# Five Householder steps in a round, in thirteen rounds, and a placing of q ahead of the first scores

**Profiler page.** One profiled execution on the slowest core, in us unless ns is written; L12 is line 12 of the kernel. 1 busy time (PEld: TensorE's weight loads), 2 busy tenths in 40 slices (PEclk: granted clock), 3 DMA queues, 4 the chain that ended last, 5 costly groups with the idle time before them and its releaser, 6 DMA issues.

```text
span 1920.5 us, 35133 instructions
## 1 busy us (share of the span) xinstructions
PE 1690.9 (88%) x14072; PEld 1450.5 (76%) x14072; DVE 1045.7 (54%) x2215; ACT 866.8 (45%) x1692; POOL 291.3 (15%) x673
## 2 busy tenths in 40 slices
PE   5987888888888878798888998999998699999999
PEld 4746666676676767677777777777777599999998
DVE  2246656575576576555666765656766434342323
ACT  1154445534544554355554454555445444343332
POOL 2022333334344333300000000000000000000000
PEclk9687999889888988999999989999999899999999
DMA  9200000000010110000001020000001160110001
GB/s 238 87 2 9 8 8 2 8 7 8 1 33 15 36 35 7 8 1 8 8 8 33 25 72 2 20 21 21 21 21 53 31 191 10 44 38 12 17 29 31
DMA packets 40878, 59.00 MB, mean 31 GB/s; under 512 B 5000, under 2 KB 34595, under 8 KB 40720
## 3 DMA queue, kind: packets, MB, share of 16 engines
q1 hardware_dynamic: 40720, 56.77, 10.5%
HBM read 48.88 MB, written 7.48 MB: 29 GB/s over the span
## 4 chain that ended last, share of the span: by engine, by line
PE 62%; DVE 21%; ACT 9%; issue 6%; POOL 1%; DMA 1%; SPq 0%; POOLq 0%; DVEq 0%; ACTq 0%
PE bank L443 22%; PE bank L771 14%; PE bank L745 4%; ACT pT L1378 4%; DVE mx L1756 4%; PE bank L647 3%; PE bank L462 3%; PE bank L716 3%; PE bank L682 2%; DVE inv L1762 2%; PE bank L430 2%; PE bank L701 2%; DVE o_lo L1777 2%; DVE g_lo L1805 1%; DVE o_sb L1774 1%
## 5 line engine op out<-in xcount | busy, mean ns | idle before, releaser
L1805 DVE TENSOR_TENSOR g_lo<-gf,g_hi 128x512 fp32r<-128x512 f32 (+1 forms) x240 | 155.5, 657 | 309.8 <-ACT gf L1392 309.7
L1392 ACT ACTIVATE g_hi<-bank 128x512 fp32r<-128x512 f32 (+1 forms) x240 | 133.6, 557 | 362.5 <-PE bank L443 362.5
L1756 DVE TENSOR_REDUCE mx<-bank 128x2 f32<-128x512 f32 x384 | 243.7, 681 | 51.6 <-PE bank L682 51.6
L1378 ACT ACTIVATE pT<-bank 128x512 f32<-128x512 f32 x384 | 197.2, 616 | 50.3 <-PE bank L701 49.7
L1143 POOL TENSOR_TENSOR rstd<-var_eps,mhalf 128x2 f32<-128x2 f32 x48 | 37.8, 788 | 914.4 <-DVE var_eps L1714 914.4
L771 PE MATMUL bank<-w_hi,g_hi 128*128 128x288 f32 x576 | 174.2, 302 | 0.0
L771 PE MATMUL bank<-w_lo,g_hi 128*128 128x288 f32 x576 | 174.1, 302 | 0.0
L771 PE MATMUL bank<-w_hi,g_lo 128*128 128x288 f32 x576 | 173.7, 302 | 0.0
L1361 ACT ACTIVATE stack_q<-bank 119x512 fp32r<-119x512 f32 x96 | 57.2, 596 | 216.5 <-PE bank L647 216.4
L443 PE MATMUL bank<-h_hi,w_hi 128*128 128x256 f32 x432 | 137.8, 319 | 1.9 <-DVE h_c L1737 1.9
L1392 ACT ACTIVATE gf<-bank 128x512 f32<-128x512 f32 (+1 forms) x240 | 132.9, 554 | 0.0
(11 more groups left out here) (319 smaller groups left out, 4689.3 us busy)
## 6 DMA issues: line engine op xcount, KB each, us to landing
gates<-gate_rows SPq DMA_DIRECT2D x72, 144.0 KB, 3.1
w_raw<-in_L_cond_w SPq DMA_DIRECT2D x3, 1296.0 KB
w_raw<-in_L_cond_w SPq DMA_DIRECT2D x3, 1152.0 KB
x_raw<-in_L_cond_w SPq DMA_DIRECT2D x2, 1296.0 KB
x<-in_x SPq DMA_DIRECT2D x1, 2304.0 KB, 17.2
x_raw<-in_L_cond_w SPq DMA_DIRECT2D x2, 1152.0 KB
out_x<-x SPq DMA_DIRECT2D x8, 288.0 KB, 2.5
wrot<-in_L_cond_W SPq DMA_DIRECT2D x1, 2268.0 KB
```

The costliest lines, as they stand in the source:

```text
L1378: nc.scalar.activation(pT[:, g % 2, h % HG, :], d.t[:, :], ACT.Exp, scale=SCALE).then_inc(d.drained, 1)
L1392: last = nc.scalar.activation(dst[:, 2 * k:2 * k + n, :].rearrange("p m s -> p (m s)"), d.t[:, 0:n * S], ACT.Gelu_apprx_tanh)
L1756: v.tensor_reduce(mx[:, hd, p, :], d.t[:, :].rearrange("p (j s) -> p j s", j=TT), AX.X, ALU.max, negate=True)\
L1805: v.tensor_tensor(lo, f, f32(hi), ALU.subtract).then_inc(g_ready, 1)
```

**Starting point.**

| what | value |
|---|---|
| time, median of 3 runs | 1909.04 us (1902.68 to 1916.56) |
| the profiled execution: time, span | 1922.27 us, 1920.5 us |
| mean granted TensorE clock | 0.937 |
| TensorE busy | 1690.9 us (88%) |
| VectorE, ScalarE, GpSimd busy | 1045.7, 866.8, 291.3 us |
| chain that ended last: PE, DVE, ACT | 62%, 21%, 9% of the span |
| round 10 (four steps) | 62.9 us |
| rounds 11, 12 (the basis) | 60.0, 52.7 us |
| round 13 (nothing at the places) | 50.5 us |

**Task.**

```python
# layers 0, 1, 3: attention and MLP, each with modulate(norm(x)) and a gate
scores = einsum('blhd,bmhd->bhlm', q * scale, k); attn = softmax(scores)
# layer 2, the rotation
v = silu(cond) @ W.T + b                 # 2016 entries for each sample
A = zeros((B, 64, 64)).at[:, iu, ju].set(v).at[:, ju, iu].set(-v)
R = expm(A)                              # applied in the basis given by P (288 x 64)
```

**Change tried.** A round has five places instead of six (`HOOKS`), so the 64 steps take rounds 0 to 12. The basis starts at slot 64, the last place of round 12, with two pieces at each of six places, and ends in round 13. Place 1 moves behind scores 4 and 5, place 4 behind the last `attend`, and place 5 is gone. `put(t, 1)` moves ahead of `scores(t, 0)`, and ScalarE copies it ahead of the step at place 0. VectorE and ScalarE have their parts at matching spots.

```diff
@@ -45,8 +45,8 @@
 N_EARLY_CONSTS = 9
 N_POOL_CONSTS = 37
 ROT_LAG = 14
-HOOKS = 6
-WY_SLOT = 11 * HOOKS
+HOOKS = 5
+WY_SLOT = RD
 EXP_ROUND = 3
 EXP_HOOKS = (0, 2, 4)
 V_PARTS = 4
@@ -404,7 +404,7 @@
             k = slot if 0 <= slot < RD else None
             j = 3 * (r - EXP_ROUND) + EXP_HOOKS.index(i) if i in EXP_HOOKS and r >= EXP_ROUND else None
             j = j if j is not None and j < 8 + MAX_SQ else None
-            w = slot - WY_SLOT if 0 <= slot - WY_SLOT < 12 else None
+            w = range(2 * (slot - WY_SLOT), 2 * (slot - WY_SLOT) + 2) if 0 <= slot - WY_SLOT < 6 else ()
             return k, j, w
 
         def entries(r, i):
@@ -616,8 +616,8 @@
                     householder(k)
                 if j is not None:
                     exponential(j)
-                if w is not None:
-                    basis(w)
+                for i_ in w:
+                    basis(i_)
 
             def ln_transposes(u, w):
                 pe.wait_ge(xn_ready[w], u + 1)
@@ -845,16 +845,15 @@
                 if t is not None:
                     put(t, 0)
                     put(t, 4)
+                    put(t, 1)
                     scores(t, 0)
                     scores(t, 1)
                     beside(r, 0)
-                    put(t, 1)
                     put(t, 5)
                     put(t, 2)
                     by_feature(t, 2)
                     scores(t, 2)
                     scores(t, 3)
-                    beside(r, 1)
                 if m is not None:
                     ln_transposes(m, 1)
                 if t is not None:
@@ -863,6 +862,7 @@
                     put(t, 7)
                     scores(t, 4)
                     scores(t, 5)
+                    beside(r, 1)
                 if m is not None:
                     if m >= 2 * NB:
                         gate(m)
@@ -904,8 +904,8 @@
                     rotate(rot, "z")
                 if t is not None:
                     attend(t, 2)
+                    attend(t, 3)
                     beside(r, 4)
-                    attend(t, 3)
                 if n is not None:
                     by_feature(n, 0)
                 if rot is not None:
@@ -916,7 +916,6 @@
                     by_feature(n, 1)
                     values(n)
                 if t is not None:
-                    beside(r, 5)
                     spread_sums(t)
                 if mlp and r < NU:
                     layer_fc2(m, 1)
@@ -1229,7 +1228,7 @@
                     householder(k)
                 if j is not None:
                     exponential(j)
-                if w == 0:
+                if 0 in w:
                     householder_vectors()
 
             for r in range(0, NU + 1):
@@ -1424,16 +1423,17 @@
                 if t is not None:
                     stacked(t, 0)
                     stacked(t, 4)
+                    stacked(t, 1)
                     beside(r, 0)
-                    for k in (1, 5, 2):
+                    for k in (5, 2):
                         stacked(t, k)
                     qk_high(t, 2)
-                    beside(r, 1)
                 if m is not None:
                     modulate(m, 1)
                 if t is not None:
                     for k in (6, 3, 7):
                         stacked(t, k)
+                    beside(r, 1)
                 if r in (NB + 1, 2 * NB + 1):
                     high_w2(layer_of(r), w2_hi, w2_raw)
                 if mlp:
@@ -1477,13 +1477,11 @@
                 if rot is not None:
                     rotate(rot, "z")
                 if t is not None:
+                    copy_o(t, 1)
                     beside(r, 4)
-                    copy_o(t, 1)
                 if n is not None:
                     qk_high(n, 0)
                     qk_high(n, 1)
-                if t is not None:
-                    beside(r, 5)
                 if r == 0:
                     high_with_bias("w1", 0, w1_hi, w1_raw, w1_c_raw, p_tmp)
                     high_w2(0, w2_hi, w2_raw)
@@ -1881,20 +1879,19 @@
                 if m is not None:
                     split_h(m, 1)
                 if t is not None:
-                    beside(r, 1)
                     maxima(t, 4)
                     maxima(t, 5)
+                    beside(r, 1)
                 if m is not None and m >= 2 * NB:
                     route(m)
                 if mlp:
                     layer_split_g(m, 0)
                 if t is not None:
+                    maxima(t, 6)
                     beside_late(r, 1)
-                    maxima(t, 6)
+                    maxima(t, 7)
                 if mlp:
                     layer_split_g(m, 1)
-                if t is not None:
-                    maxima(t, 7)
                 if r in (NB + 1, 2 * NB + 1):
                     low_w2(layer_of(r), w2_lo, w2_raw, w2_hi, b2_r[0])
                 if n is not None and r >= 0:
@@ -1935,13 +1932,10 @@
                     low(n, 1)
                     copy_v(n)
                 if t is not None:
-                    beside(r, 5)
                     normalise(t, 0)
                     normalise(t, 1)
                 if mlp and r < NU:
                     gated(m, 1, 1, "fc2_1", tmp[0])
-                if t is not None:
-                    beside_late(r, 5)
                 if mlp and r < NU:
                     residual(m, 1, ("fc2_0", "fc2_1"), (tmp[2], tmp[0]))
                     dve.wait_ge(x_new[1], m + 1)
```

**Estimate beforehand.** TensorE, busy 88%, was taken to bound the thirteen rounds with steps. Terms of -27, -7, -14, +10 and +1 us made -37 us; two thirds kept, -24 us, gave 1885 us, range 1866 to 1906 us.

**After the run.** Change in run time: +0.58%.

The kernel after took 1924.79 us (median of 20 runs, 1913.4 to 1930.26) and the kernel before 1913.24 us (20 runs, 1902.68 to 1921.31). The ratio is 1.0058, with a 95% interval of 1.0041 to 1.0075: slower by about 11 us. The profiled execution of the kernel after has a span of 1926.4 us and a mean granted clock of 0.932, against 1920.5 us and 0.937 before.

The account below looks back on a forecast made before the run.

Parts of the forecast that it names:

- Moving places 1 and 4: TensorE's waits for a Householder step's row: -27 us at place 1 in eleven rounds, -7 us at place 4.
- the discount: On the sum of -37 us: part of removed waits usually returns at the next bank or buffer; two thirds kept, -24 us.
- Place 4, 0.6 of 1.7 us: Place 4 behind the last attend: TensorE waits there for ScalarE's exponentials instead, so 0.6 of 1.72 us counts, -7 us.
- The placing of q ahead of the scores: Scores' wait for the copy of q: most of 0.8 us a round goes, in 24 rounds -14 us.
- The number of steps stays 64, so their matmuls cost the same.: Householder steps on TensorE: 64 before and after, so their matmuls cost the same; no term in the sum.
- The basis in pairs: Twelve basis pieces, two to a place: each pair should cost about 1.7 us of wait, for six pairs +10 us.
- The wait for the vectors: TensorE's 5.3 us wait stays, as the vectors' making begins only right before TensorE asks for them: +1 us.
- The strongest way to the other side: Steps stretch two more rounds, VectorE's order holds scores and maxima, pairs wait 3 us each: 1920 us, no chance given.

**Why the prediction was wrong.**

I forecast 1885 us and faster; it was 1925 us and slower. The main cause is the price of five places in a round, which the prediction set at about 11 us and which measured 27 to 28 us: half of it for the basis in pairs, half for the nine steps that moved into rounds 11 and 12, a term that the prediction put at nothing. On the other side I summed 48 us of gains, 34 for the moves and 14 for the placing of q. The 14 us did not come, and of the 34 there came 23.

- **Moving places 1 and 4: -34 us, or -23 after the discount.** I took the waits for a step's row as gone, 27 us at place 1 and 7 us at place 4. With these moves alone the kernel took 1888.7 us against 1911.7, -23 us. So the size after the discount was right by luck: two thirds was a guess that I laid on the costs as well, and the mechanism was not the one I had. The waits of 2.54 and 1.72 us that I read as one round's stand in two rounds that follow each other, and over the span TensorE waited for the row 19 times, not twice in each of eleven rounds. I looked at the row's wait of 2.5 us and not at what VectorE does behind the take-off: there it makes `qk_lo` (what is left of q and k beside their high part), which TensorE needs for the placing it now comes to earlier. TensorE's waits for the row went from 40.3 to 6.1 us over the span, those for `qk_lo` from 6.4 to 27.0 us, and all waits together only from 222 to 212 us. The gain came partly from shorter idle time and more from the clock: in round 7 it rose from 0.87 to 0.92, and 2.8 of the 4.4 us by which the round shrank are busy time of the same 512 matmuls. With `qk_lo` made ahead of the take-off the changed kernel fell from 1925 to 1884 us, which shows that the order on VectorE held back a further 41 us; its waits fell by 9 us and TensorE's busy time by 35 us. What makes the granted clock rise so much there stays open. The moves also set VectorE's last maxima ahead of a split of the feed-forward in every round, and what that does alone was not measured.
- **Place 4, 0.6 of 1.7 us.** I counted only 0.6 us of each wait as gain there. That TensorE would meet the exponentials instead was right: its waits for `pT` went from 10.8 us to 27.4 us over the span with the moves alone.
- **The placing of q ahead of the scores: -14 us.** The scores were to wait no more for ScalarE's copy of q. Their waits did fall from 20.1 to 8.7 us. But the norm's transposes, which follow, then waited for `xn` (13.9 to 26.6 us). Put back in the changed kernel, the time was 1917.7 us; added to the moved places, it went from 1888.7 to 1894.3 us. The step that failed here is the one that took a wait away at one engine's queue without asking which input the next instruction has.
- **"The number of steps stays 64, so their matmuls cost the same."** The matmuls do, the steps do not. In both pairs of kernels that differ by five or six places, with moves and placing equal, rounds 0 to 10 are only 1.2 and 3.4 us longer with all 64 steps than with 55 (790.3 against 789.1, 781.0 against 777.6 us), which is less than the 15 us that two traces of equal work differed by. The step that left a round was at place 5: with it TensorE waited 9.7 us for `o_lo` over the span (moves alone), without it 20.6 us (the changed kernel with the placing put back). So the place filled time that was lost anyway, as far as these waits tell. In rounds 11 and 12 the nine steps and the first pair are dear: 122.1 against 109.7 us, and 118.9 against 110.2. With the pairs taken apart, five places still cost 13 us by the ratios. Most of that is the clock again: of the 12.4 us that 122.1 is above 109.7, 8.6 are busy time, at a clock of 0.90 against 0.97. With `qk_lo` made ahead of the take-off the same steps and pieces took 113.6 us at a clock of 0.97, so in these traces 8.4 of the 12.4 us went with the order on VectorE. The same swap with six places in a round was not run.
- **The basis in pairs: +10 us.** I priced the wait inside each of six pairs at 1.7 us and nothing else. The waits were sized well in sum, 8.6 us in round 13, though not one by one: 0.6 to 3.7 us where I had 1.7, and the 0.9 us that I went by was a wait of the scores and not of a second piece. What was left out is the clock: round 13 had a granted clock of 0.85 where the same round with nothing at the places had 1.00, and took 69.3 us. With the second pieces later in the same round it took 52.0 us at a clock of 1.00, with 8.5 us less busy time for the same 446 matmuls, and the kernel 1909.0 us. With nothing but the pairs added, the kernel before went to 1923.7 us. So the term is 13 to 14 us in the time and 17 us in the trace of that round.
- **The wait for the vectors, 5.3 us and +1.** I let TensorE's wait for the Householder vectors stay. It fell to 1.3 us. Before, GpSimd came to them only at 812.11 us, behind the power of the next round's norm; after, it starts 0.07 us after the last take-off ends, at 889.97 us. This missed by 5 us in the kernel's favour.

Together, from the ratios: -23 for the moves, +7 for the placing, +13 for the steps in two more rounds and +14 for the pairs are +11 us, what was measured. The strongest way to the other side that I named, pairs that wait and steps that stretch two more rounds, ending at 1920 us, was much like what came. It had no chance of its own: within 1% of the time before, where both 1920 us and the measured ratio lie, had 34%.

**What to carry to other kernels.**

When a wait is taken off a queue, look up the next two or three instructions of that queue and where their inputs stand in the other engines' programs; here the next input stood right behind the one awaited, and swapping the two on VectorE was worth 41 us. The sum of the waits is not the price: compare busy time and granted clock of equal work too. Here busy time held half of what the pairs cost their round, and 35 of the 45 us between the traces with and without the swap on VectorE. Before slots of side work are merged, find out which slot is free: here the one beside a wait that stayed cost next to nothing, and the nine steps that moved out of it into two other rounds cost 13 us. Pieces that hand a result to and fro between engines cost 13 to 14 us here when they stood back to back on the engine that bounds the kernel; apart, the round with them took 52.0 us against 50.2 without.

**What the runs showed of the hardware.**

Small gaps cost more than their length, through TensorE's clock: without 8.6 us of waits a round of the same 446 matmuls was 17.3 us shorter. Stretches of the round with pairs, in the kernel after:

```profile
900.00:911.20 11.20, 11.13 (x86) 10.85 (x84) 9.06 (x20) 1.34 (x3) 0.00 (x0) 1.00 0.01 2
911.20:920.00 8.80, 4.78 (x30) 4.34 (x29) 4.43 (x12) 2.69 (x6) 0.71 (x1) 0.77 0.14 34
...
930.00:940.00 10.00, 9.35 (x56) 8.76 (x57) 3.63 (x7) 4.34 (x8) 0.00 (x0) 0.68 0.01 2
940.00:950.00 10.00, 8.54 (x60) 7.82 (x61) 4.25 (x13) 5.84 (x13) 0.69 (x1) 0.83 0.01 3
950.00:960.00 10.00, 8.36 (x104) 5.38 (x102) 1.90 (x6) 7.69 (x17) 0.00 (x0) 1.00 0.00 0
```

TensorE was busy for 4.78 of 8.80 us, with the 3.7 us wait in it, and the granted clock fell from 1.00 to 0.77; it is 0.68 from 930 to 940 us, behind the wait of 2.5 us, though TensorE was then busy for 9.35 of 10 us. By the Trainium skill, page "TensorE: Matmul & The Clock Gate", section "What's actually happening", the clock has two levels, 1.2 and 2.4 GHz, the low one is the default state and activity is what releases it. So a mean of 0.68 or 0.77 is a mixture of the two. The trace agrees in that the clock fell behind idle time and was 1.00 again from 950 to 960 us, after TensorE had been busy for 17.9 of the 20 us from 930 to 950.

VectorE's take-off at place 0 took 1.40 us in the instance below, where the median of the 64 is 0.48 us. GpSimd was then at three operations on the exponential's tiles (kernel after, timelines of VectorE and GpSimd):

```profile
540.94 1.40 DVE L1571 SCALAR_TENSOR_TENSOR qa<-qu,q,qa 64x252 f32<-64x252 f32 x1 [0.29 <-POOL q L1192]
542.26 0.67 DVE L1741 TENSOR_TENSOR qk_lo<-bank,qk_hi 108x512 fp32r<-108x512 f32 x1
```

```profile
540.87 0.61 POOL L1202 TENSOR_TENSOR ex<-ex,under 128x256 f32<-128x256 f32 x1
541.44 0.61 POOL L1203 TENSOR_TENSOR ex<-ex,under 128x256 f32<-128x256 f32 x1
542.14 1.33 POOL L1205 TENSOR_TENSOR ex<-ex,sq 128x512 f32<-128x512 f32 x1
```

The last take-off, with GpSimd idle, took 0.44 us. The Trainium skill, page "GPSIMD Engine Reference", section "1. Specifications", says that GpSimd shares its SBUF interfaces with VectorE and that they contend when VectorE's instruction has two inputs in SBUF; the take-off has two, `qu` and `qa`, and the longer take-off beside GpSimd's work agrees with it. No run here changed what GpSimd does beside a take-off, so that this is the cause is not shown.
